# Two buffers for the q and k parts of a head pair in a long attention

**Trace summary.** The page is one execution under the profiler, slowest core; times in us unless marked ns, Lnnn a source line. Parts: engine busy times, 40 slices in busy tenths (PEclk is TensorE's granted clock), DMA queues, the critical chain, the costliest instruction groups (busy, mean ns, idle before and its releaser), DMA issues. The chain is left out here.

```text
span 1398.9 us, 27897 instructions
## 1 busy us (share of the span) xinstructions
PE 1200.1 (86%) x7985; PEld 956.1 (68%) x7985; DVE 982.3 (70%) x2739; ACT 823.0 (59%) x2250; POOL 760.9 (54%) x949
## 2 busy tenths in 40 slices
PE   4998379997299999999999999999999995399991
PEld 3777369997266766676667667767677673399991
DVE  5887557876266687786777777777777773478773
ACT  3555334443266777777777777777776773244440
POOL 2266724444054665775775765765766755244443
PEclk9999589999599999999999999999999997699996
DMA  9982122221366655566565566665656660122216
GB/s 279 363 119 57 45 52 61 60 62 31 78 133 142 135 127 132 134 163 135 132 146 127 135 157 136 140 138 130 141 133 140 148 134 18 41 63 60 60 50 185
DMA packets 122657, 165.15 MB, mean 118 GB/s; under 512 B 40164, under 2 KB 84079, under 8 KB 122512
## 3 DMA queue, kind: packets, MB, share of 16 engines
q1 hardware_dynamic: 109648, 144.34, 43.9%
q0 software_dynamic: 8640, 16.93, 4.0%
q10 hardware_dynamic: 4224, 2.10, 0.5%
HBM read 26.59 MB, written 36.96 MB: 45 GB/s over the span
## 5 line engine op out<-in xcount | busy, mean ns | idle before, releaser
L1544 POOL TENSOR_TENSOR b_probs<-b_probs,b_recip 128x128 f32<-128x128 f32 (+3 forms) x512 | 352.1, 717 | 282.5 <-DVE b_recip L1768 282.5
L484 ACT ACTIVATE b_probs<-b_s_bank,b_neg_max 128x256 f32<-128x256 f32 (+3 forms) x512 | 267.2, 534 | 62.2 <-DVE b_neg_max L476 62.1
L1384 POOL DMA_INDIRECT y_rows<-f_y_sb,f_dest x142 | 139.2, 980 | 191.3 <-DVE f_y_sb L1357 186.0
L1592 PE MATMUL b_s_bank<-b_stack 128*128 128x256 f32 (+3 forms) x1024 | 215.8, 342 | 21.5 <-DMA b_stack<-b_qk 11.7
L476 DVE TENSOR_REDUCE b_neg_max<-b_s_bank 128x1 f32<-128x256 f32 (+3 forms) x512 | 214.3, 477 | 15.2 <-PE b_s_bank L468 13.4
L423 PE MATMUL b_ring<-ident,b_probs 128*128 128x128 f32 x1280 | 179.2, 282 | 25.7 <-DVE b_qk L358 25.5
L423 PEld LDWEIGHTS b_ring<-ident,b_probs 128*128 128x128 f32 x1280 | 136.5, 141 | 63.0 <-DVE b_qk L358 26.8
L495 PE MATMUL b_pv_bank<-b_pt,b_v 128*64 128x512 f32 (+3 forms) x1024 | 166.1, 445 | 8.6 <-DVE b_y L1777 5.6
L1592 PEld LDWEIGHTS b_s_bank<-b_stack 128*128 128x128 f32 x1024 | 139.0, 191 | 45.0 <-ACT b_probs L484 22.3
L1327 ACT ACTIVATE f_hid_hi<-f_hid_bank 128x384 fp32r<-128x384 f32 x142 | 69.8, 491 | 157.3 <-PE f_hid_bank L1280 157.3
L495 PEld LDWEIGHTS b_pv_bank<-b_pt,b_v 128*64 128x64 f32 x1024 | 90.8, 136 | 92.5 <-issue 66.6
(11 more groups left out here) (304 smaller groups left out, 2830.7 us busy)
## 6 DMA issues: line engine op xcount, KB each, us to landing
b_stack<-b_qk SPq DMA_DIRECT2D x128, 384.0 KB, 4.9
b_stack<-b_qk SPq DMA_DIRECT2D x128, 256.0 KB, 4.8
x_sorted<-a_blank SPq DMA_DIRECT2D x64, 260.0 KB, 5.7
b_stack<-b_qk SPq DMA_DIRECT2D x128, 128.0 KB, 4.9
f_xs<-x_sorted SPq DMA_DIRECT2D x142, 65.0 KB, 1.8
b_yc<-y_rows SPq DMA_DIRECT2D x16, 256.0 KB, 4.3
f_yc<-y_rows SPq DMA_DIRECT2D x16, 256.0 KB, 4.9
y_rows<-f_y_sb,f_dest POOLq DMA_INDIRECT x142
```

What stands on the lines that cost most here:

```text
L484: nc.scalar.activation(probs[:, P_AT[i]:P_AT[i] + (i + 1) * P], s_tile(sc, i), ACT.Exp, bias=sc.neg_max[:, i:i + 1], accum_out=sums[:, i:i ...
L1384: nc.gpsimd.indirect_dma_start(out=g.y_rows, out_offset=bass.IndirectOffsetOnAxis(dest[:, i:i + 1], 0), in_=y_sb[i % NY][:], in_offset=Non ...
L1544: nc.gpsimd.tensor_tensor(part, part, recip[:, i:i + 1].to_broadcast([P, (i + 1) * P]), ALU.mult).then_inc(probs_done, 1)
L1592: nc.tensor.matmul(s_tile(sc, i), stack[u % 2][:, 0, i * P:i * P + P], stack[u % 2][:, part, 0:(i + 1) * P], start=(i == S_GROUPS[group][0 ...
```

**Timings so far.**

- median of 3 runs: 1400.0 us (1399.67 to 1402.59)
- profiled execution: time, span: 1400.67 us, 1398.9 us
- stretch 366 to 1160 us (attention b): PE, PEld busy: 742.27, 544.66 of 794.00 us
- same stretch: DVE, ACT, POOL busy: 581.51, 575.69, 499.06 us
- same stretch: granted TensorE clock, DMA share: 0.99, 0.60
- the same, of 760 to 860 us alone: PE busy: 94.54 of 100.00 us
- copy of b_qk to b_stack, issue to landing (min, median, max): 3.6, 4.9, 6.6 us

**Computes.**

```python
def _L0_attn_b_ref(x, Q, K, V, W):           # x: (8, 512, 128), layer-normed
    ...
    q = jnp.einsum('qdh,bcd->bhcq', Q, x) * sq
    k = jnp.einsum('qdh,bcd->bhcq', K, x) * sq
    v = jnp.einsum('vdh,bcd->bhcv', V, x) * sv
    att = jnp.einsum('bhcq,bhCq->bhcC', q, k) / d_query
    ...
    att = jnp.where(causal, att, -jnp.inf)
    p = jax.nn.softmax(att, axis=-1)
    y = jnp.einsum('bhcC,bhCv->bhcv', p, v)
    z = jnp.einsum('dvh,bhcv->bcd', W, y) * (math.sqrt(d_embed / d_value) / num_heads)
    return z
x = x + _L0_attn_a_ref(_layernorm(x, axis=-1), ...)
x = x + _L0_ffn_ref(_layernorm(x, axis=-1), ...)
x = x + _L0_attn_b_ref(_layernorm(x, axis=-1), ...)
x = x + _L0_ffn_ref(_layernorm(x, axis=-1), ...)
```

**Modification.** The tile b_qk becomes two tiles of the same size, taken in turn by pair. The copies of pair p read tile p % 2. ScalarE and VectorE, ahead of the splits of pair p, wait for the copies of pair p-2 in place of those of pair p-1. Nothing else in the program differs.

```diff
--- before.py
+++ after.py
@@ -1460,8 +1460,8 @@
         v = sb("v", [P, 2 * VW], F32)
         y = sb("y", [P, T], F32)
         y_parts = (sb("y_hi", [P, T], F32R), sb("y_lo", [P, T], F32R))
-        qk = sb("qk", [P, 4, T], F32R)
-        q, k = (qk[:, 0, :], qk[:, 3, :]), (qk[:, 1, :], qk[:, 2, :])
+        qk = [sb(f"qk{i}", [P, 4, T], F32R) for i in range(2)]
+        q, k = [(at[:, 0, :], at[:, 3, :]) for at in qk], [(at[:, 1, :], at[:, 2, :]) for at in qk]
         stack = [sb(f"stack{i}", [P, 3, T], F32R) for i in range(2)]
         stack_in = [sem(f"stack_in{i}") for i in range(2)]
         yc_in = sem("yc_in")
@@ -1501,7 +1501,7 @@
 
             def stacked(u):
                 pair, half = divmod(u, 2)
-                rows = qk[half * KD:half * KD + KD].bitcast(F32)
+                rows = qk[pair % 2][half * KD:half * KD + KD].bitcast(F32)
                 to = stack[half][:].bitcast(F32)
                 sp.wait_ge(rg.lo_done, rg.lo["k", pair])
                 wait(sp, sc.s_full, (u - 1) * len(S_GROUPS))
@@ -1681,9 +1681,9 @@
                     nc.scalar.activation(y_parts[0][:], y[:], ACT.Copy).then_inc(y_hi_done, 1)
                 if paired(u) is not None:
                     for copied in stack_in:
-                        wait(act, copied, paired(u) * 3 * 16)
-                    split_hi(nc, act, rg, ("q", paired(u)), q[0])
-                    split_hi(nc, act, rg, ("k", paired(u)), k[0])
+                        wait(act, copied, (paired(u) - 1) * 3 * 16)
+                    split_hi(nc, act, rg, ("q", paired(u)), q[paired(u) % 2][0])
+                    split_hi(nc, act, rg, ("k", paired(u)), k[paired(u) % 2][0])
                 if coming(u, TURNED) is not None:
                     turned(coming(u, TURNED))
                 if leaving(u, ROWS) is not None:
@@ -1751,9 +1751,9 @@
                     shift(nc, dve, g, rt.m, leaving(u, APPLIED))
                 if paired(u) is not None:
                     for copied in stack_in:
-                        wait(dve, copied, paired(u) * 3 * 16)
-                    split_lo(nc, dve, rg, ("q", paired(u)), q[1], q[0])
-                    split_lo(nc, dve, rg, ("k", paired(u)), k[1], k[0])
+                        wait(dve, copied, (paired(u) - 1) * 3 * 16)
+                    split_lo(nc, dve, rg, ("q", paired(u)), q[paired(u) % 2][1], q[paired(u) % 2][0])
+                    split_lo(nc, dve, rg, ("k", paired(u)), k[paired(u) % 2][1], k[paired(u) % 2][0])
                 if coming(u, TURNED) is not None:
                     turned(coming(u, TURNED))
                 if leaving(u, SCORED) is not None:
```

**Outcome.** Run time went down by 1.2%.

The changed kernel takes 1382.2 us (median of 4 runs, 1381.15 to 1387.57), the kernel before 1400.47 us: 18.3 us less, a ratio of 0.9875 with a 95% interval of 0.9847 to 0.9903. In both profiled executions TensorE, VectorE, ScalarE and GpSimd compute the same instructions in the same order, 7985 matmuls among them.

What follows compares the result with a forecast made beforehand. The prediction took TensorE to bound attention b. Savings of 11.4 + 4.4 + 5.0 = 20.8 us, cut to an estimated four tenths, 8.3 us, gave 1391.7 us, between 1380 and 1400.5 us.

Steps and rivals of the forecast that it cites:

- TensorE bounds the stage, and time is won only where its waits shrink: Attention b: matmuls fill nearly all of the stage at almost full clock, in one order, so only shorter TensorE waits win.
- The change removes ScalarE's wait for the copies, 28.1 us in all: Splits in attention b: ScalarE's idle wait for the copies of the pair ahead to land goes, 28.1 us in all.
- 0.9 us in each of 31 pairs, and the low split often hangs on VectorE's maxima anyway: ScalarE waits 0.9 us in 31 of 64 pairs; earlier high parts often hardly move VectorE's low split, behind its maxima.
- One pair with a wait of 0.47 us: Pair shown: high parts start at 813.01, VectorE's maxima last until 813.59, low split starts at 813.73, so it hardly moves.
- VectorE is held 11.4 us by ScalarE, and that much can come off the transposes' wait: ScalarE held VectorE 14 times, 11.4 us; that can come off TensorE's 25.5 us of waits for low parts.
- 4.4 us less in the scores' wait for copies, 5.0 us less in their wait for exponentials: Score matmuls: earlier copies can save 4.4 us of waits, earlier exponentials 5.0 us of waits for the scores' banks.
- Four tenths of an upper sum of 20.8 us, so 8.3 us: Attention b: of 11.4 + 4.4 + 5.0 = 20.8 us, an estimated four tenths is won, 8.3 us.
- a next wait that would take over: Part of the 20.8 us only turns into waits for the projection, the maxima or GpSimd's scaling; no separate size.
- Copies of two pairs could overlap and land later: Earlier splits shift serving order; scores' copy waits double, 4.4 us more, giving 1404.4 us; chance of over 0.2% slower 0.08.

**Why the prediction was right in direction and too small in size.**

The main cause of the 18.3 us: ScalarE no longer stands before its q and k splits (it writes the high parts of q and k, VectorE the low parts) until the copies of the head pair ahead have landed. With both tiles in place but the old wait put back, the kernel took 1401.2 us against 1400.6 us before. With VectorE alone still waiting it took 1386.3 us, so 14.3 us come with ScalarE's earlier start. With the wait relaxed in only six of the 64 pairs, those in whose slot two 256 KB row loads stand in SyncE's queue ahead of the awaited copies, it took 1389.4 us.

- *TensorE bounds the stage, and time is won only where its waits shrink.* This held in the main. The score matmuls and the transposes of probabilities lost 10.7 us of idle time and 6.1 us of recorded busy time, 16.8 of 18.0 us of span. The busy part was not foreseen: the same instructions in the same number were recorded shorter. At most 1.7 us of the gain, an estimate, can be TensorE's clock, which stood at the lower of its two levels (1.2 in place of 2.4 GHz) for 3.4 us more of this stage before than after.
- *The change removes ScalarE's wait for the copies, 28.1 us in all.* This held: 2.9 us are left. The Trainium skill, DMA: Bandwidth & Descriptors, in its Rules for kernel authors, says to issue a DMA early and to wait late on its semaphore. The trace agrees: the wait that came a pair later lost 25.2 us of its 28.1 us.
- *0.9 us in each of 31 pairs, and the low split often hangs on VectorE's maxima anyway.* Here the prediction went wrong first. 0.9 us was a mean of unlike waits: six of 1.8 to 3.05 us in slot 8 of a sequence (the slot of its ninth head), 12.6 us together, and 25 others of (28.1 - 12.6) / 25 = 0.6 us, with one more of 2.33 us among them. One pair with a wait of 0.47 us was read as an example of all. In the six long ones VectorE's maxima are through first, and its low split stands idle for ScalarE's high parts 0.45 to 2.73 us each time, 5.5 us together. In the fifth sequence the maxima end at 825.93 us, ScalarE's splits start at 826.78 us, the low split starts at 827.51 us after 0.54 us of idle time, and the transposes behind it wait 1.21 us. By the medians the six long waits gave back 11.2 us, 0.9 us for each us of wait; the slots themselves became 9.4 us shorter, 0.7 us for each.
- *VectorE is held 11.4 us by ScalarE, and that much can come off the transposes' wait.* About half did: VectorE's hold fell to 3.0 us, the transposes' wait from 25.5 to 19.4 us, so 6.1 us came off.
- *4.4 us less in the scores' wait for copies, 5.0 us less in their wait for exponentials.* The first did not come: 11.7 us became 12.2 us. The second did, from 8.8 to 3.0 us. ScalarE's exponentials stand behind its splits and start earlier with them, also in a pair whose low split hardly moves: counted from the slot's start, in the pair that the prediction read the low split came 0.09 us earlier and the exponentials 0.41 us.
- *Four tenths of an upper sum of 20.8 us, so 8.3 us.* This is the term that was mis-sized. The sum's own three terms gave 6.1 - 0.5 + 5.8 = 11.4 us, 0.55 of it. The other part of the gain came from recorded busy time, which the sum put at nothing. That the measured gain, 18.3 us, is 0.88 of the sum is therefore no sign that its terms were right. The range, 1380 to 1400.5 us, held the time, 2.2 us from its fast end, by its width: 8.3 us is less than half of what came. The share was taken off for a next wait that would take over. Little of that is seen: ScalarE's idle time for the projections at the splits rose from 5.9 to 7.5 us, that of its exponentials for the maxima stayed at 62.1 and 62.0 us, and TensorE waited 1.3 us, once, for GpSimd's scaling.
- *Copies of two pairs could overlap and land later.* They did not land later: from issue to landing the median was 4.9 us before and 5.0 us after, the longest 6.6 and 6.5 us.

**What to carry to other kernels.**

Before a wait is priced by its mean, list its single occurrences: a few long ones at regular places point to something else in the same queue. Here six long waits gave back 0.7 to 0.9 us for each us of wait, the others by difference about half of theirs. And follow the engine that waits past its next instruction: in the one pair looked at closely, the exponentials behind ScalarE's splits carried the delay on to TensorE, while the low split hardly moved. A second buffer takes such a wait out wherever it arises. With the single buffer kept and the row loads moved behind the copies that were awaited, by two changed conditions, the kernel took 1391.8 us: 8.8 us less than before, and no memory was spent. The Trainium skill, Trainium Kernel Development and Optimization, in Best Practices, advises to double-buffer so that DMA overlaps with compute; in this case the overlap was already there, with TensorE busy for 94.54 of 100 us in the middle of the stage before the change, and the gain was the wait of an engine that also had the exponentials to do.

**What the runs showed of the hardware.**

Issuing is not free on SyncE's queue: the two 256 KB loads held it for 1.98 us, and the third copy of a head took 604 ns at best but 1475 ns in the median to issue. A wait can also show up as busy time of TensorE. In one slot of this stage, at a granted clock of 1.00 before and after, the same eight score matmuls were recorded with 1.06 + 0.74 = 1.80 us when a wait of 0.34 us broke their row, and with 1.52 us in one piece. Over the whole program PE's busy time fell by 7.6 us (1200.1 to 1192.5) with the same 7985 matmuls. The Trainium skill, Perfetto Trace Analysis, in Tensor Engine Instruction (MATMUL, LD_WEIGHTS), says that the profiler estimates a matmul's end and doesn't observe it. That is a reason to read busy time with care, though no run here shows an end by itself.
